# Four chained attention layers on one core: new engine orders, and a prologue on two load queues

### What does this kernel compute?

```python
# L0: causal self attention, cross attention with context (16 heads of 16), feed forward, each with a layer norm
z = _mha(x, x, Wq1, Wk1, Wv1, mask0, causal=True);        x1 = _layernorm(x + z, ln1_g, ln1_b)
z = _mha(x1, context, Wq2, Wk2, Wv2, mask1, causal=False); x2 = _layernorm(x1 + z, ln2_g, ln2_b)
z = jnp.maximum(x2 @ fc1_w.T + fc1_b, 0.0) * mask0
x = _layernorm(x2 + (z @ fc2_w.T + fc2_b) * mask0, ln3_g, ln3_b)
# L1: one-head attention over the context through a gate of 4, then attention with itself
attended = _attention(norm_F_L, norm_X, norm_X, scale)
h = jax.nn.gelu(attended @ fc1_w.T + fc1_b, approximate=False)
cross_attended = h @ fc2_w.T + fc2_b
# L2: one more attention over the context
# L3: attention of 8 heads of 32, then a state space scan, and a shift by the mean of the probabilities
x = residual + _mha(x, base_n, W_qkv, b_qkv, W_o, b_o)
U = (_layernorm(x, g2, beta2) @ W_in.T + b_in) @ Bmat
s = jax.nn.silu(s @ A.T) + u_t                   # 128 steps in turn, over all batches
mod = program_probs.mean(axis=1) @ W_prog.T + b_prog
return residual + states @ Cmat + mod[:, None, :]
```

### What does the change do?

It has four parts.

1. `PROGRAM` and `BANKS` are replaced by others. The steps are the same, some with another lag: on TensorE `self_in.e0` goes from 2 to 1 and `real.ccT` from 4 to 5; some of ScalarE's, VectorE's and GpSimd's steps move by one; on the sync queue `mix_out.load` goes from 6 to 5, `self_att.load` from 1 to 2 and `pair.load` from 3 to 4. In TensorE's order the four `values` of an attention half stand side by side.
2. `y5` is 128 columns wide, so that `yT` transposes 128x128 and not 128x5.
3. In the prologue the row and column tables are loaded through ScalarE's queue, and the six weights whose columns are reordered are loaded as they lie into `in_rows` (one transfer each instead of four) and copied in order by ScalarE.
4. The probabilities are loaded first, both halves at once, into `shared` and into space of `trn_all`; VectorE sums them, and does most of the clearing, in the first block, beside the loads.

```diff
 PROGRAM = {
     "pe": """
-        self_in.e0@2 mix_att.scores.00@6 ctx_att.turn.10@4 ctx_att.values.00@4 ctx_att.values.01@4 ctx_att.turn.12@4
-        ctx_att.turn.11@4 pair.yT@5 ctx_att.values.03@4 ctx_att.turn.13@4 pair.cross@5 self_att.causal.02@2
-        ctx_att.values.02@4 ctx_att.values.12@4 self_att.causal.00@2 self_att.causal.03@2 ctx_att.values.10@4
-        ctx_in.x1T@3 self_att.causal.01@2 ctx_att.back.0@4 self_att.scores.01@2 self_att.scores.02@2
-        self_att.scores.00@2 self_att.scores.03@2 ctx_att.values.11@4 ctx_att.values.13@4 mix_att.turn.03@6
-        mix_in.k@5 ctx_att.back.1@4 mix_att.turn.02@6 ctx_in.q@3 pair.ncT@5 self_att.causal.10@2 mix_att.values.02@6
-        mix_att.values.03@6 mix_att.turn.00@6 self_in.len@2 pair.sc2@5 self_att.turn.01@2 mix_att.turn.01@6
-        self_att.causal.11@2 self_att.causal.12@2 mix_att.values.00@6 self_att.scores.10@2 self_att.scores.11@2
-        self_att.scores.12@2 pair.pT2@5 mix_att.values.01@6 ctx_in.cT@3 pair.av@5 mix_in.v@5 ffn.x2T@4 ctx_in.k@3
+        mix_att.scores.00@6 ctx_att.turn.12@4 ctx_att.values.01@4 ctx_att.values.03@4 ctx_att.values.00@4
+        ctx_att.values.02@4 pair.yT@5 ctx_att.turn.10@4 ctx_att.turn.11@4 pair.cross@5 self_att.causal.02@2
+        ctx_in.x1T@3 real.ccT@5 ctx_att.turn.13@4 mix_in.k@5 ctx_att.back.0@4 self_att.causal.00@2
+        ctx_att.values.10@4 ctx_att.values.13@4 ctx_att.values.12@4 ctx_att.values.11@4 self_att.causal.03@2
+        self_att.causal.01@2 self_att.scores.01@2 self_att.scores.03@2 self_att.scores.02@2 self_att.scores.00@2
+        mix_att.turn.03@6 ctx_att.back.1@4 ctx_in.q@3 mix_att.turn.02@6 pair.ncT@5 self_in.len@2 mix_att.turn.00@6
+        self_in.xT@1 pair.sc2@5 self_att.causal.11@2 self_att.causal.10@2 self_att.causal.12@2 mix_att.turn.01@6
+        self_att.scores.10@2 self_att.scores.12@2 self_att.scores.11@2 mix_att.values.00@6 mix_att.values.02@6
+        mix_att.values.01@6 mix_att.values.03@6 pair.pT2@5 self_att.turn.01@2 ctx_in.cT@3 pair.av@5 mix_in.v@5
...
     "sp": """
-        mix_out.load@6 mix_out.store@6 mix_out.store_u@6 ctx_in.load@2 self_att.load@1 self_in.load@0 pair.load@3
+        pair.load@4 ctx_in.load@2 self_att.load@2 mix_out.load@5 mix_out.store@6 self_in.load@0 mix_out.store_u@6
     """,
...
-        ctxb_sb = shared[:, 0:S // 2 * NP].rearrange("p (s n) -> p s n", n=NP)
...
+        probs_in = [t[:, 0:S // 2 * NP].rearrange("p (s n) -> p s n", n=NP)
+                    for t in (shared, trn_all[:].rearrange("p k a w -> p (k a w)"))]
+
+        in_rows = {n: trn_all[:, 8 + k, :, :] for k, n in enumerate(("q3", "k3", "q1", "k1", "q2", "k2"))}
...
-        y5 = sb("y5", [128, G, 5])
+        y5 = sb("y5", [128, G, 128])
...
                 nc.vector.memset(w_cross[:], 0.0).then_inc(cleared, 1)
+                nc.vector.memset(ones_b[:], 1.0)
...
+                for c in range(2):
+                    dve.wait_ge(half_in[c], 16)
+                    nc.vector.reduce_sum(msum[:, c, 0:NP], probs_in[c].rearrange("p s n -> p n s"), AX).then_inc(means, 1)
+                dve.wait_ge(means, 2)
+                nc.vector.tensor_tensor(msum[:, 0, 128:128 + NP], msum[:, 0, 0:NP], msum[:, 1, 0:NP], ALU.add).then_inc(means, 1)
...
+            @block.scalar
+            def _(act):
+                n = 0
+                ctxb_v = ctxb_d.rearrange("b (c s) n -> b c s n", c=2)
+                for c in range(2):
+                    act.dma_start(probs_in[c], ctxb_v[:, c, :, :]).then_inc(half_in[c], 16)
+                for name, t in rows.items():
+                    act.dma_start(t[:], dram["row_" + name].partition_broadcast(128)).then_inc(loaded_b, 16)
+                    n += 16
+                for name, t in cols.items():
...
-                    for a in range(DH):
-                        for m in range(DH):
-                            sp.dma_start(t[:, a, m * 128:(m + 1) * 128].rearrange("p (r c) -> p r c", c=32),
-                                         w[:, a, :].rearrange("p (r m c) -> p m r c", m=DH, c=32)[:, m]).then_inc(loaded, 16)
-                            n += 16
+                    sp.dma_start(in_rows[name], w).then_inc(loaded, 16)
+                    n += 16
...
-                for c in range(2):
-                    dve.wait_ge(mods, 16 * (c + 1))
-                    nc.vector.reduce_sum(msum[:, c, 0:NP], ctxb_sb.rearrange("p s n -> p n s"), AX).then_inc(prep, 1)
-                    dve.wait_ge(prep, 7 + c)
...
+            @block.scalar
+            def _(act):
+                for name, src in in_rows.items():
+                    for a in range(DH):
+                        last = nc.scalar.activation(wt[name][:, a, :].rearrange("p (m r c) -> p m r c", m=DH, c=32),
+                                                    src[:, a, :].rearrange("p (r m c) -> p m r c", m=DH, c=32), ACT.Copy)
+                    last.then_inc(ordered, 1)
...
-                        last = nc.tensor.transpose(t[0:5, b * S:(b + 1) * S], y5[:, b, :], ident[:])
+                        last = nc.tensor.transpose(t[:, b * S:(b + 1) * S], y5[:, b, :], ident[:])
```

More of the change, by code:

```diff
@@ L144 @@
[L144 to L148, removed]
@@ L149 @@
-        self_att.values.11@2 ctx_att.scores.10@3 ctx_att.scores.12@3 ctx_att.scores.13@3 ctx_att.scores.11@3
-        self_in.k@1 pair.CT@4 real.ccT@4 mix_out.h6T@6 pair.FT@4 self_att.back.1@2 ctx_att.turn.03@3 real.h5T@5
-        pair.sc1@4 ctx_att.turn.02@3 pair.vx@4 mix_in.q@5 pair.pT1@4 mix_out.u@6 pair.av1@4
+        mix_att.scores.00@6 ctx_att.turn.12@4 ctx_att.values.01@4 ctx_att.values.03@4 ctx_att.values.00@4
+        ctx_att.values.02@4 pair.yT@5 ctx_att.turn.10@4 ctx_att.turn.11@4 pair.cross@5 self_att.causal.02@2
@@ new lines @@
+        self_att.scores.10@2 self_att.scores.12@2 self_att.scores.11@2 mix_att.values.00@6 mix_att.values.02@6
+        mix_att.values.01@6 mix_att.values.03@6 pair.pT2@5 self_att.turn.01@2 ctx_in.cT@3 pair.av@5 mix_in.v@5
+        self_att.turn.00@2 ffn.x2T@4 ctx_in.k@3 ffn.fc1@4 real.x4T@5 ctx_in.e0@3 self_att.turn.03@2
+        self_att.causal.13@2 real.screal@5 ffn.fc2@4 mix_out.o@6 real.pTreal@5 self_att.turn.12@2 self_att.turn.02@2
+        real.av@5 ctx_in.len@3 self_att.scores.13@2 ctx_att.scores.03@3 ctx_att.scores.00@3 ctx_att.scores.01@3
@@ new lines @@
+        ctx_att.scores.02@3 self_att.values.00@2 self_att.values.02@2 self_att.values.03@2 self_att.values.01@2
+        self_in.q@1 self_att.turn.11@2 self_att.turn.10@2 ctx_in.v@3 self_att.turn.13@2 self_att.back.0@2
+        self_in.v@1 ctx_att.turn.00@3 ctx_att.turn.01@3 self_att.values.12@2 self_att.values.13@2
+        self_att.values.10@2 self_att.values.11@2 ctx_att.scores.10@3 ctx_att.scores.13@3 ctx_att.scores.11@3
+        ctx_att.scores.12@3 pair.CT@4 self_in.k@1 mix_out.h6T@6 pair.FT@4 ctx_att.turn.03@3 real.h5T@5
@@ L152 @@
+        self_att.back.1@2 pair.sc1@4 mix_in.q@5 ctx_att.turn.02@3 pair.vx@4 pair.pT1@4 mix_out.u@6 pair.av1@4
+        self_in.e0@1
     """,
     "act": """
[L154 to L166, removed]
+        ctx_att.exp.10@4 pair.exp1@5 mix_in.q@6 pair.vx@5 pair.pT1@5 ctx_att.probT.02@4 ctx_att.exp.13@4
@@ new lines @@
+        self_att.ln1@3 pair.gelu@5 ctx_att.probT.12@4 ctx_att.outT.0@4 pair.yT@5 mix_att.exp.03@6 pair.cross@5
+        ctx_att.probT.10@4 ctx_att.probT.11@4 mix_att.exp.02@6 ctx_att.probT.13@4 mix_att.exp.00@6 ctx_in.x1T@3
+        real.ccT@5 pair.lnN@5 mix_att.exp.01@6 ctx_att.outT.1@4 mix_att.probT.03@6 ctx_in.q@3 pair.ncT@5
+        mix_att.probT.02@6 mix_att.probT.00@6 self_att.exp.01@2 self_in.xT@1 self_att.exp.00@2 mix_att.probT.01@6
+        pair.exp2@5 ctx_att.ln2@4 pair.pT2@5 self_att.probT.01@2 ctx_in.cT@3 self_att.exp.03@2 self_att.exp.02@2
@@ new lines @@
+        ffn.x2T@4 mix_in.v@5 self_att.exp.12@2 mix_out.attT@6 self_att.probT.00@2 ctx_in.k@3 real.x4T@5
+        self_att.exp.11@2 self_att.probT.03@2 real.expreal@5 real.pTreal@5 ctx_att.x1r@3 self_att.probT.02@2
+        ffn.ln3@4 self_att.exp.10@2 self_att.probT.12@2 self_att.outT.0@2 mix_out.ln6@6 self_att.exp.13@2
+        self_att.probT.11@2 self_in.q@1 ctx_att.exp.00@3 ctx_att.exp.01@3 self_att.probT.13@2 ctx_in.v@3
+        self_att.probT.10@2 pair.lnF@4 self_in.v@1 ctx_att.exp.03@3 pair.lnC@4 self_att.outT.1@2 ctx_att.probT.01@3
@@ L167 @@
+        ctx_att.exp.02@3 ctx_att.probT.00@3 real.ln5@5 pair.HCT@4 self_in.k@1 ctx_att.exp.12@3 pair.FT@4
+        ctx_att.probT.03@3 real.h5T@5 mix_out.h6T@6 ctx_att.exp.11@3
     """,
     "dve": """
-        self_att.ln1ve@3 self_in.nz@2 self_in.count@2 mix_att.max.03@6 mix_att.max.00@6 mix_att.max.02@6
-        mix_att.centre.03@6 mix_att.centre.02@6 mix_att.max.01@6 mix_att.centre.00@6 mix_att.centre.01@6
-        mix_att.sum.03@6 self_in.spread@2 mix_att.recip.03@6 pair.lnNstats@5 pair.lnNaggr@5 ctx_in.amax@3
@@ L172 @@
[L172 to L186, removed]
@@ L187 @@
-        self_att.ln1stats@2 mix_out.u@6 pair.a4r@4 self_att.ln1aggr@2 pair.a4@4
```

(128 more changed lines are left out.)

15 lines of the change are left out of this document (removed).

### What does the profiler show before the change?

One profiled execution on the slowest core, in us unless ns is written; L12 is line 12 of the kernel. 1 busy time (PEld: TensorE's weight loads), 2 busy tenths in 40 slices (PEclk: granted clock), 3 DMA queues, 4 the chain that ended last, 5 costly groups with the idle time before them and its releaser, 6 DMA issues. The chain is left out here.

```text
span 4370.2 us, 112146 instructions
## 1 busy us (share of the span) xinstructions
PE 4126.5 (94%) x37357; PEld 3357.6 (77%) x37547; DVE 3476.5 (80%) x9517; ACT 3181.7 (73%) x6721; POOL 2891.6 (66%) x3172
## 2 busy tenths in 40 slices
...
DMA packets 127586, 159.99 MB, mean 37 GB/s; under 512 B 23925, under 2 KB 114362, under 8 KB 122618
## 3 DMA queue, kind: packets, MB, share of 16 engines
...
## 5 line engine op out<-in xcount | busy, mean ns | idle before, releaser
L988 ACT ACTIVATE probT<-bank 128x512 f32<-128x512 f32 x1280 | 741.4, 597 | 340.3 <-PE bank L730 337.0
L1144 DVE TENSOR_REDUCE mx<-bank 128x4 f32<-128x512 f32 x1280 | 834.4, 681 | 138.1 <-PE bank L700 104.2
L1155 DVE TENSOR_TENSOR prob<-bank,mx 128x512 f32<-128x512 f32 x1280 | 857.5, 683 | 40.1 <-PE bank L730 15.4
L978 ACT ACTIVATE prob<-prob 128x512 f32<-128x512 f32 x1280 | 783.5, 638 | 29.3 <-DVE prob L1155 28.0
L968 ACT ACTIVATE turned<-bank 128x512 f32<-128x512 f32 x896 | 531.8, 602 | 346.5 <-PE bank L652 192.7
L730 PE MATMUL bank<-ident,prob 128*128 128x128 f32 x5120 | 750.3, 280 | 31.8 <-POOL prob L1480 20.9
L730 PEld LDWEIGHTS bank<-ident,prob 128*128 128x128 f32 x5120 | 569.3, 142 | 126.9 <-issue 92.3
L660 PE MATMUL bank<-turned,shared 128*128 128x256 f32 x2560 | 606.0, 384 | 2.3 <-ACT turned L968 2.3
L660 PEld LDWEIGHTS bank<-turned,shared 128*128 128x128 f32 x2560 | 473.9, 191 | 81.7 <-issue 23.2
L1469 POOL TENSOR_SCALAR shared<-turned,half_of 128x512 f32<-128x512 f32 x256 | 397.9, 1565 | 200.7 <-ACT turned L968 200.7
L1390 POOL TENSOR_TENSOR rs_ln<-ve_ln,half 128x2 f32<-128x2 f32 x320 | 225.8, 705 | 333.1 <-DVE ve_ln L1133 333.1
...
## 6 DMA issues: line engine op xcount, KB each, us to landing
shared<-in_x SPq DMA_DIRECT2D x128, 256.0 KB, 3.5
...
```

Source lines behind the costliest of these rows:

```text
L978: nc.scalar.activation(flat(t), flat(t), ACT.Exp, scale=SCALE[p]).then_inc(*st["act"].mark(f"exp.{b}{r}"))
L988: nc.scalar.activation(flat(t), banks.of(f"{att}.turn.{b}{r}")[:, :], ACT.Copy).then_inc(*st["act"].mark(f"probT.{b}{r}"))
L1144: nc.vector.tensor_reduce(m[:], banks.of(f"{att}.tile.{b}{r}")[:, :].rearrange("p (h t) -> p h t", h=4), AX, ALU.max)\
L1155: nc.vector.tensor_tensor(t[:], banks.of(f"{att}.tile.{b}{r}")[:, :].rearrange("p (h t) -> p h t", h=4), maxes.of(f"{att}.max.{b}{r}")[:]. ...
```

### How long did it take before?

| | before |
|---|---|
| time, median of 3 | 4374.66 us (4370.78 to 4374.66) |
| the profiled execution | 4371.99 us, span 4370.2 us |
| TensorE busy | 4126.5 us (94%), weight loads 3357.6 us |
| VectorE busy | 3476.5 us (80%) |
| ScalarE busy | 3181.7 us (73%) |
| GpSimd busy | 2891.6 us (66%) |
| TensorE busy in the first 100 us | 12.4 us |
| TensorE busy, 4100 to 4250 us | 85.3 us |
| TensorE busy, 4250 us to the end (the scan) | 111.5 us |

### Did it help?

Change in run time: -3.7%.

The kernel after takes 4211.09 us (4207.95 to 4213.18) beside 4372.95 us for the kernel before on the same chip: a ratio of 0.963, 95% interval 0.9613 to 0.9646. The forecast was 4245 us, with a range of 4200 to 4305.

The account below looks back on a forecast made before the run. The prediction took TensorE to bound the loop over 64 groups. From 4375 us it took 90 (`values` runs), 42 (prologue) and 7 (loop's end), giving 4236, and left 9 for new waits: 4245 us, range 4200 to 4305.

Parts of the forecast that it names:

- The direction: Whole kernel: the change makes it faster, chance 0.94; same 0.02, slower 0.04.
- the main mechanism: TensorE in the loop: going in and out of narrow products costs time; joining ten `values` runs into five saves 90 us.
- 9 us set aside for new waits: Whole kernel: 9 us added to the sum of 4236 us for new waits, giving 4245 us.
- The price of 0.28 us: TensorE in the loop: each removed `values` run saves 0.28 us, five in each of 64 groups, 90 us.
- The way to be slower: Loop: four `values` need all `probT` and `prob` buffers filled; TensorE waits over 2.3 us more a group, about 4390 us; slower 0.04.
- The prologue: Ahead of the loop: first block ends near 36 us, second keeps 19; first x near 56, not 98.72, 42 us saved.
- The full-width transpose of `y5`: TensorE in the loop: it removes a narrow pair too, perhaps 5 us, not counted in the sum.
- The step that failed: TensorE in the loop: the 5 column transpose of `y5` counted as narrow, so widening it saves perhaps 5 us.
- The end of the loop: POOL waits 22.6 us for the modulation row behind the scan's input; loading it one group earlier saves perhaps 7 us.

### Why was the prediction right, and where its terms were off?

The forecast was 4245 us with a range of 4200 to 4305, and the time came out at 4211.09 us beside 4372.95. The direction and the main mechanism held. The 34 us between forecast and time are several small misses: the loop and its end gave more than their terms, the start of the loop had no term, and 9 us set aside for new waits were not needed.

**Main cause: five runs of narrow products fewer in each group on TensorE.** The forecast said that a run of `values` (products of 32 columns) between two full-width products costs 0.28 us beyond its own steps, and that joining ten runs into five in each of 64 groups gives 90 us. In the trace 58 steady groups took 100.2 us less, because a group went from 62.31 to 60.58 us, 1.73 less. That splitting the runs costs this time is shown by the new order with three of them split again: nothing else moved, no row of waits for another engine came to more than 1.2 us in 2800, a group took 61.76 us, and the kernel 4279.8 us. (Changes to and from the 32-row `scores` were not tried by themselves.)

The price of 0.28 us was about right. In that run the split inside the context attention cost 0.24 us. And from starts in the traces, two runs of 16 products take 0.58 us each and one of 32 takes 1.01, and four full-width transposes between two narrow runs take 0.59 us and not 0.44; together a run costs 0.30. At 0.29 us, five runs are 1.45 of the 1.73 us (an estimate). The other 0.28 us of a group had no term. The stretch from one small narrow product (`e0`) to the `scores` behind it is 0.17 of them: 0.53 us before and 0.36 after. Which of the new lags and banks gives these 0.28 us was not tested. The Trainium skill says of the mechanism (TensorEngine Tiling (Array Packing), Key Properties): "Changing tiling mode (not just tile) drains the TensorE". The traces agree in that every narrow run set apart costs time, 0.24 to 0.30 us in float32 at a granted clock of 1.00 for its two changes; they do not show the drain itself.

**One kind of run costs more, and the new order leaves time in it.** The two splits in the last attention (`mix_att`) cost 0.45 us each. There a `values` step fills only two of the four quarters of 32 partitions, and steps on different quarters take less time side by side: the same 32 products took 1.47 us in the new order (steps 0, 2, 1, 3) and 1.03 in a run with the order 2, 3, 0, 1. Two steps on different quarters took 0.59 us together, two on the same quarters 0.99. By these figures, as an estimate, that order would take another 0.44 us off each of the 64 groups, 28 us, if no new wait comes of it; it was not tried in the kernel after.

**Fewer waits were not the cause in the loop.** TensorE seemed to idle 25.9 us of 2800 in the kernel before, but its trace lacked 129 matmul records there; with the same orders behind the new prologue the idle time was 6.1 us, 0.14 us a group, and in the kernel after it is 0.17.

**The way to be slower was real, and the new order avoids it.** The forecast named it: a run of four `values` needs all its inputs ready, so TensorE could wait for ScalarE and VectorE in their fixed orders, over 2.3 us a group. With the runs joined inside the old orders the kernel took 4401.7 us, 0.65% slower than before: TensorE waited 1.54 us a group for ScalarE's copies, a group took 62.85 us and not 62.31, and the waits lost more than the joining gave. With five of the runs split in the new order it took 4381.0 us, 0.77 us of a group being new waits. So the gain needs both: the runs, and steps of the other engines placed to feed them.

**The prologue was sized well.** The forecast put the first load of x at 56 us; it came at 60.73, so 38.0 us were saved and not 42. The second block of the prologue kept its 19 us (18.7). The first ended at 42.0 us and not 36; transfers fill much of it, with the DMA engines busy 0.91 of the first 25 us, but what set its end was not tested. Alone, the new prologue gave 4333.3 us, 39.0 less than before.

**The full-width transpose of `y5` gave nothing.** The forecast thought that it removes a narrow pair, perhaps 5 us, and left this out of its sum. With `y5` narrow again the kernel took 4206.9 us, a ratio of 0.962 (0.9607 to 0.9633) beside 0.963: nothing measurable. The step that failed took a transpose of 5 columns for a narrow product. Between full-width transposes it takes 0.11 us like them, and the run of `values` ahead of it ends no sooner than ahead of a full-width one.

**The end of the loop gave 18.0 us, not 7.** The modulation row's load, now issued ahead of the scan's input, is about 10 of them: with the load late again it landed 58.8 us after its issue, GpSimd sat idle 24.4 us before the addition that takes it, and the last group's last product began 9.6 us later. (The whole kernel took 4218.5 us, 7.4 more.) The other 8 us, and 7.6 us at the start of the loop for which the forecast had no term, are left for the new orders and banks; which of their steps gives them was not tested.
